# Attention with two head pairs in turn at the start, whole-tile values and four-step context blocks

## The diff under test

The first two head pairs take turns: tiles run in the order (0,0) (0,1) (1,0) (1,1) (0,2) (1,2) (0,3) (1,3) (0,4) (1,4) (0,5) (1,5) (0,6) (0,7) (1,6) (1,7), written (pair, query tile), and then pairs 2 to 7 as before. So T, V and P of pair 0 are spread over 272 steps. The value work becomes one fill of 512 tokens (half as many fills, each of twice the work), and one eviction per pair for all its tokens. Context blocks have four steps, two per slot; two slots do one half of the key rows, two the other, and the next block begins with the side on which the last one ended, so that the side changes every fourth slot. The last block of a tile is one slot later than before. The loads at the start are put in another order and cut into smaller pieces; weights of the values come after the second token tile. Normalizing token tiles 8 to 31 moves from ScalarE to GpSimd, and the reciprocal deviations are made for two token tiles at once. The weight conversion transfers are issued at every twelfth slot from 150 on. The second stage is untouched.

```diff
-    if it == 0:
-        return [(5, [0, 1, 2])]
-    return ([(5, [0, 1, 2, 3])] + [(i + 3, [i, i + 1]) for i in range(4, 4 * it, 2)]
-            + [(4 * it + 4, [4 * it, 4 * it + 1, 4 * it + 2])])
+    last = [(4 * it + 5, [4 * it, 4 * it + 1, 4 * it + 2])]
+    return [[(i + 5, [i, i + 1]), (i + 6, [i + 2, i + 3])] for i in range(0, 4 * it, 4)] + [last]
+def group_order(nIT):
+    f = [(0, 0), (0, 1)] if nIT > 1 else [(0, 0)]
+    for it in range(nIT):
+        if (0, it) not in f:
+            f.append((0, it))
+        if it + 2 < nIT:
+            f.append((1, it))
+    f += [(1, it) for it in range(nIT) if (1, it) not in f]
+    return f + [(g, it) for g in range(2, NG) for it in range(nIT)]
...
+        self.order = group_order(nIT)
+        self.pos = {a: G for G, a in enumerate(self.order)}
+        self.steps = [(g, it, i) for g, it in self.order for i in range(4 * it + 3)]
...
-        for g in range(NG):
-            for it in range(nIT):
-                blocks = context_blocks(it)
-                b = self.first[g, it]
-                for n, (slot, steps) in enumerate(blocks):
-                    for second in range(2):
-                        self.half_at.setdefault(b + slot + second, []).append(len(self.halves))
-                        self.halves.append(([b + i for i in steps], second, n == 0, n == len(blocks) - 1))
-                    for i in steps:
-                        self.freed[b + i] = len(self.halves)
-                self.group_end[self.group_index(g, it)] = len(self.halves)
-                self.end_slot.setdefault(b + slot + 1, []).append(self.group_index(g, it))
+        nblock = 0
+        for G, (g, it) in enumerate(self.order):
+            blocks = context_blocks(it)
+            b = self.first[g, it]
+            for n, parts in enumerate(blocks):
+                for k in range(2):
+                    for m, (slot, steps) in enumerate(parts):
+                        slot += k * len(parts)
+                        self.half_at.setdefault(b + slot, []).append(len(self.halves))
+                        self.halves.append(([b + i for i in steps], k ^ (nblock & 1), n == 0 and k == 0 and m == 0,
+                                            n == len(blocks) - 1 and k == 0, k == 0))
+                        for i in steps:
+                            self.freed[b + i] = len(self.halves)
+                nblock += 1
+            self.group_end[G] = len(self.halves)
+            self.end_slot.setdefault(b + slot, []).append(G)
...
+        f = []
+        for G, (g, tt) in enumerate(self.order):
+            if G in (0, 1):
+                f += [("T", 0, tt, 0), ("T", 0, tt, 1)]
+            ahead = G > 0 and G + 1 < len(self.order) and self.order[G + 1][0] == 0
+            if ahead:
+                f += [("T", 0, self.order[G + 1][1], 0)]
+            f += [("P", g, tt, 0)]
+            if ahead:
+                f += [("T", 0, self.order[G + 1][1], 1)]
+            if g % 2 == 0:
+                f += [("V", g // 2, tt, 0)]
...
+        cost = {"T": 16 * 64, "P": 16 * 216, "V": 16 * 216}
+        room = 1060
         due, early = [], []
         for kind, g, tt, part in self.fill:
             if kind == "V":
                 due.append(self.first[2 * g, tt] - 5)
-                early.append(self.first[2 * g - 1, 0] + 6 if g > 0 else -99)
+                early.append(self.last_step(2 * g - 2, nIT - 1) + 7 if g > 0 else -99)
             elif kind == "T":
                 due.append(self.first[0, tt] - 12)
-                early.append(-99)
+                early.append(5 if tt >= 2 else -99)
             else:
-                due.append(self.first[g, tt] - (9 if (g, tt) < (0, 4) else 14))
-                early.append(self.first[g - 1, 0] if g > 0 else -99)
+                due.append(self.first[g, tt] - (9 if g < 2 and tt < 4 else 14))
+                G = self.pos[g, tt]
+                early.append(max([self.last_step(g - 2, nIT - 1) + 1 if g > 1 else -99]
+                                 + [self.last_step(*self.order[G - 10]) + 1 if G >= 10 else -99]))
...
-        for s in (-10, -9, -8, -7, -6, -5, -4, -3):
+        for s in (-6, -5, -4, -3, 0, 1, 1):
...
+            if rt < 4:
+                a, b, c = -12 + rt, -10 + rt, -8 + rt
+            elif rt < 8:
+                a, b, c = -1, 1, 1
+            else:
+                a, b, c = max(s - 9 + rt % 2, 1), max(s - 7, 4), max(s - 6, 4)
+            self.stats_at.setdefault(a, []).append(rt)
+            fixed[a] = fixed.get(a, 0) + 1600
+            if rt % 2 == 0:
+                self.rstd_at.setdefault(b, []).append(rt)
+                self.xnorm_at.setdefault(c, []).append(rt)
...
+                        for rt in range(r0, r0 + 2):
+                            pool.wait_ge(s_fill, tokens_done(rt - 3))
+                            pool.tensor_scalar(xnb[rt % 3], xl[rt % 6], lnag[:, 2 * rt:2 * rt + 1], lnsc[:, rt:rt + 1],
+                                               ALU.subtract, ALU.mult).then_inc(s_xnp, 1)
...
-                for dst, src in ((tri, tri_d), (bqs, bq_l), (bks, bk_l),                                  (bvb, bv_l.broadcast_to([128, D]))):
+                for dst, src in ((bqs, bq_l), (bks, bk_l), (tri, tri_d)):
                     sp.dma_start(out=dst, in_=src).then_inc(s_small, 16)
-                for dst, src in ((ctab, ctab_d), (stab, stab_d)):
-                    sp.dma_start(out=dst[:, 0:1024], in_=src[:, 0:1024]).then_inc(s_tab, 16)
+                load_tables(0)
+                sp.dma_start(out=bvb[:, 0:256], in_=bv_l[:, 0:256].broadcast_to([128, 256])).then_inc(s_bv[0], 16)
...
+                                    for k in range(2):
+                                        o = [f[:, k * 256:(k + 1) * 256] for f in F]
+                                        m0 = half_rows(second, o[0], xnT4[:, d, rt + k, :], x, start and k == 0, stop)
+                                        m1 = half_rows(1 - second, o[1], xnT4[:, d, rt + 2 + k, :], x, start and k == 0, stop)
...
-                        ps, second, first, last = plan.halves[k]
+                        ps, second, first, last, begins = plan.halves[k]
                         g, it, _ = plan.steps[ps[0]]
-                        G = plan.group_index(g, it)
-                        if k > 0:
+                        G = plan.pos[g, it]
+                        if k > 0 and second != plan.halves[k - 1][1]:
                             pe.wait_ge(s_ctx, 2 * k)
-                        if not second and not last:
+                        if begins and not last:
                             pe.wait_ge(s_exp, ps[-1] + 1)
-                        if not second and first and G > 0:
+                        if first and G > 0:
                             pe.wait_ge(s_cev, 2 * G)
-                        if not second and first and it == 0 and g in (0, 2):
+                        if first and it == 0 and g in (0, 2):
                             pe.wait_ge(s_one, 4 if g == 2 else 3)
-                        if not second and last:
+                        if last:
...
-                                                   i == 0 and not second, False)
+                                                   i == 0 and first, False)
...
-                    for rt in rt_at.get(s + 5, []):
-                        q = rt
-                        act.wait_ge(s_aggr, rt + 1)
-                        act.activation(lnlg[:, q:q + 1], lnag[:, 2 * q + 1:2 * q + 2], AF.Ln,
-                                       bias=epsv).then_inc(s_lnl, 1)
-                        act.wait_ge(s_lnl, rt + 1)
-                        act.activation(lnsc[:, q:q + 1], lnlg[:, q:q + 1], AF.Exp, scale=-0.5).then_inc(s_rstd, 1)
...
-                        ps = FF.rearrange("p (r z g h c) -> p r z g h c", r=2, z=2, g=2, h=2, c=64)[:, :, 0]
+                        ps = FF.rearrange("p (r g h c) -> p r g h c", r=4, g=2, h=2, c=64)
...
+                            dve.tensor_add(V4[v % 3][:, 4 * tt:4 * tt + 4, 0:3:2, :], ps[:, :, gi, :, :],
+                                           bias.unsqueeze(1).broadcast_to([128, 4, 2, 64])).then_inc(s_fev, 1)
```

More of the change, by code:

```diff
@@ L60, in __init__ @@
         self.nIT = nIT
-        self.steps = [(g, it, i) for g in range(NG) for it in range(nIT) for i in range(4 * it + 3)]
+        self.order = group_order(nIT)
+        self.pos = {a: G for G, a in enumerate(self.order)}
+        self.steps = [(g, it, i) for g, it in self.order for i in range(4 * it + 3)]
         self.n = len(self.steps)
@@ L84, in __init__, with last_step @@
         self._vector_jobs(nIT)
-    def group_index(self, g, it):
-        return g * self.nIT + it
+    def last_step(self, g, it):
+        return self.first[g, it] + 4 * it + 2
     def _order(self, nIT):
[L91 to L101, removed]
+        f = []
[10 more added lines that the diff above has]
+                f += [("V", g // 2, tt, 0)]
         self.fill = f
@@ L142, in _place @@
         acc = 0.0
-        ended = -9
```

(141 more changed lines are left out.)

42 lines of the change are left out of this document (15 added, 27 removed).

## The program it belongs to

```python
xn = _layernorm(x)                      # over 1024
q, k, v = xn @ Wq.T + bq, xn @ Wk.T + bk, xn @ Wv.T + bv
q, k = rope(split_heads(q)), rope(split_heads(k))
scores = where(causal, q @ k.T / sqrt(64), -inf)
s = softmax(scores) @ v  ->  merge heads  ->  @ Wo.T + bo
g = silu( (silu(xn @ wg.T) * (xn @ wu.T)) @ wd.T )   # wg, wu, wd = int / 127
return x + s * g
```

## Baseline

| what | value |
| --- | --- |
| time, median of 3 runs | 2435.65 us (2426.54 to 2731.24) |
| the profiled execution's own time | 2430.64 us |
| its span, slowest core | 2429.1 us (the cores: 2414.4 to 2429.1) |
| TensorE matmul busy | 2255.7 us, 93% |
| ScalarE busy | 1213.4 us, 50% |
| VectorE busy | 1061.5 us, 44% |
| stretch from 0 to 1310 us (attention) | all 1088 exponentials over both heads, 1012.7 us of ScalarE, lie in it |
| stretch from 1310 to 2429 us (the second stage) | TensorE busy 1101.7 of 1119 us |

### Profiler output for the unedited kernel

One profiled execution on the slowest core, in us unless ns is written; L12 is line 12 of the kernel. 1 busy time (PEld: TensorE's weight loads), 2 busy tenths in 40 slices (PEclk: granted clock), 3 DMA queues, 4 the chain that ended last, 5 costly groups with the idle time before them and its releaser, 6 DMA issues.

```text
span 2429.1 us, 46912 instructions; the slowest of 8 cores (2414.4 to 2429.1 us)
## 1 busy us (share of the span) xinstructions
PE 2255.7 (93%) x16281; PEld 1095.2 (45%) x16384; DVE 1061.5 (44%) x2208; ACT 1213.4 (50%) x1442; POOL 104.1 (4%) x198
## 2 busy tenths in 40 slices
PE   2678989999899999999998999999999999999998
PEld 1344445554455544555433444444444444444444
DVE  3666585655856567475752122221312113221322
ACT  2357879899798989989896101011110101111110
POOL 0000101000000010000000000000101000000000
PEclk9789999999999999999999999999999999999999
DMA  6220343003230040000015556565655656565553
GB/s 182 63 89 28 60 77 65 15 9 58 43 56 10 8 77 19 6 12 6 11 48 148 178 146 212 154 204 152 204 153 158 201 152 204 150 206 153 171 152 104
DMA packets 115150, 251.67 MB, mean 104 GB/s; under 512 B 14448, under 2 KB 22768, under 8 KB 112624
## 3 DMA queue, kind: packets, MB, share of 16 engines
q1 hardware_dynamic: 99216, 181.03, 25.3%
q0 software_dynamic: 15712, 67.65, 11.7%
HBM read 250.72 MB, written 44.04 MB: 121 GB/s over the span
## 4 chain that ended last, share of the span: by engine, by line
PE 82%; DVE 6%; ACT 5%; issue 4%; DMA 2%; SPq 0%; DVEq 0%; ACTq 0%
PE CC L481 17%; PE SS L607 13%; PE FF L481 11%; PE SS L544 9%; PE SS L621 7%; PE FF L621 7%; PE CC L607 7%; PE FF L607 7%; ACT PR L665 5%; PE SS L634 2%; PE CC L634 2%; DMA VT<-x 1%; DMA lnx<-wsc 1%; DVE nrm L711 1%; PE FF L495 1%
## 5 line engine op out<-in xcount | busy, mean ns | idle before, releaser
L665 ACT ACTIVATE PR<-SS 128x1024 bf16<-128x1024 f32 (+1 forms) x1088 | 1012.7, 1002 | 164.4 <-PE SS L544 157.8
L481 PE MATMUL CC<-PR,VT 64*128 64x512 bf16 (+3 forms) x4608 | 630.2, 364 | 33.8 <-DVE nrm L711 24.6
L544 PE MATMUL SS<-QK 64*128 64x512 bf16 (+3 forms) x2304 | 425.7, 363 | 59.5 <-ACT PR L665 36.0
L481 PEld LDWEIGHTS CC<-PR,VT 64*128 64x128 bf16 x4608 | 226.1, 94 | 260.2 <-issue 178.9
L607 PE MATMUL SS<-xnT,lnx 128*128 128x512 bf16 x1506 | 337.9, 379 | 5.2 <-DMA lnx<-wsc 3.6
L481 PE MATMUL FF<-xnT,wqk 64*128 64x512 bf16 x2048 | 312.1, 383 | 7.6 <-DVE xnT L739 5.1
L544 PEld LDWEIGHTS SS<-QK 64*128 64x128 bf16 x2304 | 135.2, 94 | 261.4 <-issue 206.1
L607 PEld LDWEIGHTS SS<-xnT,lnx 128*128 128x128 bf16 x1536 | 150.0, 98 | 185.6 <-issue 5.0
L621 PE MATMUL SS<-lnx,QK 128*128 128x512 bf16 x754 | 225.4, 379 | 0.7
L621 PE MATMUL FF<-lnx,QK 128*128 128x512 bf16 x753 | 225.2, 379 | 0.8
L688 ACT ACTIVATE rsc<-FF 128x512 bf16<-128x512 f32 x32 | 17.4, 594 | 374.1 <-PE FF L621 374.1
(11 more groups left out here) (72 smaller groups left out, 1550.3 us busy)
## 6 DMA issues: line engine op xcount, KB each, us to landing
lnx<-wsc SPq DMA_DIRECT2D x576, 256.0 KB, 2.7
wsc<-wf_l POOLq DMA_DIRECT2D x72, 256.0 KB, 4.1
VT<-x POOLq DMA_DIRECT2D x32, 512.0 KB, 9.3
out<-VT POOLq DMA_DIRECT2D x56, 256.0 KB, 3.3
lnx<-x SPq DMA_DIRECT2D x17, 512.0 KB, 4.4
ctx_d<-cbs SPq DMA_DIRECT2D x64, 128.0 KB, 1.9
VT<-x SPq DMA_DIRECT2D x15, 512.0 KB, 4.8
wqk<-ctx_d POOLq DMA_DIRECT2D x4, 1024.0 KB, 12.2
```

The costliest lines, as they stand in the source:

```text
L481: return pe.matmul(out, w[r], x[r], start=start, stop=stop, skip_group_check=True, tile_position=(64 * h, 0))
L544: mm = pe.matmul(Sl[(s + 1) % 2][:, h * 512 + off:h * 512 + off + w], Ks[g % 2][64 * h:64 * h + 64, j * 128:(j + 1) * 128], q[64 * h:64 * ...
L665: act.activation(P3[s % 8][:, :, 0:w], Sl3[s % 2][:, :, 0:w], AF.Exp, scale=0.125).then_inc(s_exp, 1)
```

## Timing with the edit

New time over old: 1.0372, so slower.

The change makes the kernel slower. The ratio to the kernel before is 1.0372, with a 95% interval of 1.0287 to 1.0456. Two executions took 2520.76 and 2522.24 us, 2521.5 us in the middle; in the other two the cores of one die ran at a lower clock (the median of all four is 2658.24 us), and all ratios, and all times and differences that follow, leave such executions out. The spans of the profiled execution are 2513.5 to 2519.2 us over the cores, so no single core or die is behind it. On the profiled core attention's last exponential ends at about 1401 us, on that of the kernel before at 1309 us: the whole loss lies in attention.

What follows compares the result with a forecast made beforehand. The prediction took attention to decide the time, near TensorE's limit from 300 us on and held by chains of waits before. From 2431 us, minus 72 for the order, plus 5 for eviction: 2364, rounded to 2365 us, range 2330 to 2410.

Steps and rivals of the forecast that it cites:

- the late release: Attention: four-step blocks free the exponentials' buffers later, ScalarE and TensorE wait for each other; 109 us, outside the sum.
- a gain of 72 us for the new order of tiles: Attention's start: pair 1's tiles between pair 0's bring step 272 at 383 us instead of 455, 72 us less.
- The second stage is untouched and the time is decided in attention.: Second stage: 1119 us with TensorE almost always busy, not changed; attention decides the time.
- 1.18 us a step from 62 us on: Attention's first 272 steps: assumed pace with the new order, above the later 1.09, ending them at 383 us.
- VectorE, at some 280 us of work for the first 272 steps, is nearly full: Attention's first 272 steps: VectorE's work estimated at some 280 us, nearly full, with work per step above the later mean.
- Moving the normalizing to GpSimd and the earlier loads help little: Work moved from ScalarE to GpSimd and earlier loads: little help, as TensorE's work is not less; no size given.
- the wait for eviction grows by some 5 us: Attention's context blocks: tiles end a slot later, so the 23.9 us of eviction waits may grow by some 5 us.
- The strongest way to the other side: Attention: buffers freed later cost about 0.1 us a slot over 1088 slots, about 2475 us; slower by over 2%: chance 0.05.
- the 66 us of gain: Attention's net gain in the forecast: 72 us less for the order, 5 us more for eviction, 2431 to rounded 2365 us.

## Looking back

### Why the prediction was wrong

The main cause of the measured outcome is the release of the exponentials' buffers. The four-step context blocks free the first buffers of a block in the slot right before the one that wants them, so about every fifth exponential waits for the end of the context product (155 waits on 777 exponentials, 111.8 us between 300 and 1200 us; none in the kernel before), and TensorE then waits for that exponential (57.9 us, before 12.0). The changed kernel took 2521.5 us. With the blocks put alone into the kernel before it took 2512.6 us, the ratio 1.036 against 1.037 for the whole change. With the blocks alone taken out of the changed kernel it took 2422.6 us. With the blocks kept, a release one slot earlier gave 2436.4 us and a ninth buffer 2430.8 us, both without such waits from 300 to 1200 us.

Two steps of the forecast of 2365 us failed, and together they are the 157 us between it and the measured 2521.5 us. The sum had no term for the late release, though the prediction named it: it cost 99 us. And it had a gain of 72 us for the new order of tiles, of which nothing came: without the blocks the kernel took 2422.6 us, 58 us above the forecast.

Point by point:

- **The second stage is untouched and the time is decided in attention.** Right. The loss lies in attention, whose last exponential ends 91 us later: from 300 to 1200 us 777 exponentials over both heads were done, against 846 before.
- **The new order takes away 72 us.** Wrong; this was the step that the forecast of a gain hung on. I took 1.18 us a step from 62 us on for the first 272 steps, which would end them at 383 us. That was a guess between the later pace of 1.09 and the early one, and not worked out from a row. In the changed kernel with the old blocks, 279 exponentials are done by 455 us; before, 273 are. The order alone, in the kernel before, gave 2449.2 us, a ratio of 1.0095: a loss. I had taken the idle time of TensorE before 300 us as due to the amount of fill work per step. But taking pair 1's tiles in turn with pair 0's puts short tiles in place of long ones, and each tile, however short, has its projection, rotation, eviction and normalizing. With the order alone, VectorE's work between 60 and 300 us went from 151 to 161 us, TensorE's busy time from 184 to 175, and the exponentials done by 300 us from 129 to 118. TensorE's waits for the evictions of fill work rose from 12.3 to 33.2 us there.
- **VectorE, at some 280 us of work for the first 272 steps, is nearly full.** Wrong: in the changed kernel with the old blocks it is busy 162 of the 240 us from 60 to 300 us, and 241 of the 395 us up to 455 us, where those steps are done. TensorE is busy 175 of the 240 us. No engine is full there, which points to a chain of dependent steps over several engines; that this chain holds the stretch was argued from the waits and not shown by a run.
- **Moving the normalizing to GpSimd and the earlier loads help little.** Not shown for the loads. Together with the whole-tile values they gave back some 26 us, since the order alone loses 1% and the change without the blocks loses nothing. For the normalizing wrong on this evidence: with it on ScalarE, and four slots later, the kernel without the new blocks was 30 us slower. How the 30 us divide between the engine and the slots stays open.
- **The context blocks remove no TensorE work and hardly any wait, and the wait for eviction grows by some 5 us.** Right in size for the eviction (23.9 to 27.0 us), which was beside the point; wrong on the other waits, as the blocks brought ScalarE's new wait of 111.8 us.
- **The strongest way to the other side: late buffers, about 0.1 us a slot.** Right in mechanism and close in size: 99 us over 1088 slots are 0.09 us. The 0.1 us was worked out from no row, so the closeness is in part luck. It was in hand before and priced, but left out of the sum and weighed at almost nothing: the chance of a loss over 2% was put at 0.05. The check was arithmetic on the plan: eight buffers, the first released with slot i+7, the next use in slot i+8, no slot of slack where there had been three or more for most steps. My sum for that path, 2475 us, also still had the 66 us of gain in it; without that gain it comes out at 2541 us, against 2521 measured.

### What to carry to other kernels

When a change regroups consumers, write down for every buffer in the ring the slot of its last read and the slot of its next write, before looking at the instructions saved: with no slot of slack for every fifth exponential the kernel took 2521.5 us, with at least one slot for each, by an earlier release or by one more buffer, 2436.4 or 2430.8 us, over 3% less. When a stage is slow at its start, ask of the work that is put in place of what was spread whether it is lighter for the engines there; here the short tiles, with a fixed cost each, were not, and the new order alone cost 1%.

### What the runs showed of the hardware

GpSimd took 3.78 us to normalize a tile of 128x1024 from float32 to bf16, where ScalarE took 1.22 to 1.25 us in the kernel before. When it had just begun such a tile, an operation of VectorE with two inputs in SBUF took longer. In the run with everything but the blocks (the timeline, and the instructions of the tile cbs from 60 to 320 us, with least, median and most ns):

```profile
143.45 3.78 POOL L424 TENSOR_SCALAR lnx<-lnx,lnag,lnsc 128x1024 bf16<-128x1024 f32 x1 [22.37 <-ACT lnsc L728]
143.77 1.41 DVE L796 TENSOR_TENSOR cbs<-nrm 64x512 bf16<-64x512 f32 x1 [0.17 <-DVE nrm L791]
145.21 0.69 DVE L798 TENSOR_TENSOR cbs<-nrm 64x512 bf16<-64x512 f32 x1
```

```profile
L796 DVE TENSOR_TENSOR cbs<-nrm x11: 682/684/1410, 106.0 to 312.7; 64x512 bf16<-64x512 f32 x11
```

The multiply of 143.77 us took 1410 ns against a median of 684. In that run, up to 330 us, 38 multiplies of VectorE with two inputs in SBUF began while GpSimd normalized. The three that began within the first 0.7 us of a GpSimd instruction all took longer: 1.41 us for 0.68, 1.03 us for 0.42 and 0.78 us for 0.42. The other 35 began 1.1 us or more into one and took their usual time. In the kernel before, where ScalarE normalizes, no such multiply from 60 to 300 us took longer than usual (685 ns at most for the first kind, 419 for the second).

The Trainium skill, SBUF — State Buffer, section "SBUF: two separate sides", states that VectorE with two SBUF inputs and a GpSimd operation that reads SBUF take a shared pair of ports as an exclusive lock, and that the one that starts first holds it for its whole instruction while the other fully blocks. The trace agrees in so far as the three slow multiplies fit such a conflict. It does not show a block for the whole of GpSimd's instruction: the first multiply shown began 0.3 us into it and lasted 0.7 us longer than usual, and the next multiply, at 145.21 us, took its usual 0.69 us with GpSimd still at work until 147.23 us. Spans on GpSimd are rough, but hardly by 2 us here, as the next one starts at 147.21 us. In this kernel the effect is small: the three lost 1.7 us together.
